# Low parts of six expert blocks by accumulating transfers, the second norm on POOL, and all shared steps parked for the slot loop

## The chip, the cores and the metric

One core of one Trainium2 chip. The time is device microseconds of one launch, the median of several runs; lower is better. Engine names are those of the profile: PE (TensorE), DVE (VectorE), ACT (ScalarE), POOL (GpSimd), SP (SyncE, which only issues transfers here).

## The reference, cut to what matters

1024 tokens of width 256 go through two layers, each with a layer norm ahead of it and a residual sum behind it.

- First layer: each token belongs to one of four experts by its id; an expert has one 256 x 256 context `c`, and the token gets `(silu(h c^T) * (h c^T)) c^T` of its own expert alone.
- Second layer: a gate picks the two best of eight experts per token by softmax; each expert is a gated two-step product with 176 hidden columns; besides, a shared expert with 352 hidden columns runs on every token. `out = x + w1*e1(h) + w2*e2(h) + shared(h)`.

All products have full float32 accuracy in effect: every operand is split into a high part that TensorE takes exactly (fp32r) and a low part, and three of the four products of parts are summed.

## The kernel before, in words

Every engine runs its own list of instructions in the order in which it is written by hand; semaphores tie the lists together. A wait holds up everything behind it on its engine.

**Stage 1, the pair loop.** Tokens are gathered sorted by expert (POOL, L349). A loop of `PAIRS` = 11 steps (plus two to drain) takes one tile of 128 tokens and one expert each: `apply_a` (ACT) normalises, `turn_ht` (PE) transposes, `ht_high`/`ht_low` (ACT/DVE) split, `up_a`, `turn_hid`, `down_a` (PE) are the products, and `add_result` (DVE) adds to the residual `xt`. While it runs, weights come in. There are 11 blocks: three of the shared expert (768 columns) and eight of the routed experts (1216 columns, 608 KB). For blocks 0 to 3 ACT makes the high part; for blocks 4 to 10 a transfer issued on POOL (`weights_cast`, L370) writes the rounded copy straight into `we_hi`, while SP loads the raw block into `w_raw`. POOL makes the low part of all eleven by a subtraction (`weights_lo`, L379).

**Second norm.** When the residual of two tiles is final, DVE takes their statistics (`norm_stats`, L697 and L699), POOL makes the scale and the shift of a group m of two tiles (`norm_2(m)`, L361, L354, L365), standing in POOL's list between the subtractions, and ACT applies them (`apply_2`, L505, inside ACT's list of the pair loop). `turn_2(m)` and `gate(m)` on PE, with `h2_high`/`h2_low`, make the transposed, split rows and the logits.

**Routing.** `choose` (DVE) picks two experts for the first six tiles and later for the last two; `count` (PE), `early_places`/`late_places`, `number_slots` (DVE), `number` (PE) and `number_rows` (DVE) give each token's place in 23 tiles of 128 rows, called slots, sorted by expert. POOL gathers the rows of each slot (L398) from a copy in HBM that SP stores.

**Shared expert.** 12 steps; `up(n)` is 12 matmuls, `hidden` multiplies, `hidden_hi`/`hidden_lo` split, and `down(q)` sums three steps into a result for two tiles. Steps 0 to 2 run in the pair loop (`AT_ONCE`), steps 3 to 9 before the slots, with their up results parked in SBUF, steps 10 and 11 among the slots; so do the downs 1 to 3.

**Slot loop.** 23 slots: `slot_turn`, `slot_products`, `hid_turn`, `slot_results` on PE with splits on ACT and DVE; POOL scatters each result (L404). PE's first wait of this stage asks for the experts' numbers and for all eleven low parts (`pe.wait_ge(w_los, BLOCKS)`). Then results are read back, combined (L992) and stored (L410).

Of the kernel before, what the change touches and what calls it, by code (L numbers as in the profile page):

```python
# [42 lines left out]
FILLERS = 5  # L43
# [5 lines left out]
WEAVE = 9  # L49
CAST = SHARED_TILES + 1  # L50

AT_ONCE, BEFORE_SLOTS = 3, 10
UPS_AMONG_SLOTS = {2: 10, 4: 11}
HIDDENS_AMONG_SLOTS = {1: 3, 2: 4, 3: 5, 6: 6, 7: 7, 8: 8, 11: 9, 12: 10, 13: 11}
DOWNS_AMONG_SLOTS = {5: 1, 10: 2, 15: 3}
UP_USES = [use for i in range(PAIRS + 2) for use in (("pair", i), ("shared", i - WEAVE))
           if use[1] in range(PAIRS if use[0] == "pair" else AT_ONCE)]
UP_USES += [("shared", n) for n in range(AT_ONCE, BEFORE_SLOTS)]
UP_USES += [use for i in range(TILES) for use in (("slot", i), ("shared", UPS_AMONG_SLOTS.get(i)))
            if use[1] is not None]  # L60
# [18 lines left out]
def build(nc, x, tok, ctx_t, gate_t, w_shared, w_expert, consts, eye, rows2, result_rows, out):  # L79
    with ExitStack() as ctx:  # L80
# [14 lines left out]
        for name, cols in CONSTS.items():  # L95
# [61 lines left out]
        sg = sb("sg", [P, 2, TG])  # L157
# [40 lines left out]
        source_row = sb("source_row", [P, TILES], I32)  # L198
        w_flat = w_raw[:, :, :].rearrange("p a n -> p (a n)")
# [3 lines left out]
        passed = f32(c_hi[0:1, :, :]).rearrange("p e n -> p (e n)")[:, 0:3 * EB * TILES].rearrange(  # L203
            "p (i h e) -> p i h e", i=TILES, h=3)
        halves = [w_flat[:, 2 * TG * k:2 * TG * k + 2 * TG] for k in range(TOP * NT * D // (2 * TG))]
        halves += [f32(c_hi[:, EA - 1, :])]
# [72 lines left out]

        def halves_of(n):  # L280
            return halves[n - AT_ONCE]

        def hidden_low_done(eng, n):

            if n < AT_ONCE:
                eng.wait_ge(hid_los, n + 1)
            else:
                eng.wait_ge(hid_los_dve, n - AT_ONCE + 1)
# [22 lines left out]
        def _(sp):  # L311
# [15 lines left out]
            for b in range(BLOCKS):  # L327
                load_weights(b)
            for m in range(GROUPS):
                store_rows(m)  # L330
            sp.wait_ge(w_los, BLOCKS)
# [10 lines left out]
        def _(pool):  # L342
# [39 lines left out]
            def hidden_lo(n):  # L382
                pool.wait_ge(hid_his, n + 1)
                if n >= SPLITS:
                    pool.wait_ge(downs, (n - SPLITS) // SHARED_TILES + 1)
                pool.tensor_tensor(h_lo[:, n % SPLITS, :], hb[:, n % 2, :], f32(h_hi[:, n % SPLITS, :]),
                                   ALU.subtract).then_inc(hid_los, 1)
# [68 lines left out]
        def _(act):  # L456
# [56 lines left out]
            def silu(n):  # L513
                act.wait_ge(ups, n + 1)
                if n < AT_ONCE:
                    if n >= 2:
                        act.wait_ge(hiddens, n - 1)
                    act.activation(sg[:, n % 2, :], up_of("shared", n)[:, 0:TG], ACT.Silu).then_inc(silus, 1)
                else:
                    if n == AT_ONCE:  # L520
                        act.wait_ge(w_los, BLOCKS)
                    act.activation(halves_of(n)[:, 0:TG], up_of("shared", n)[:, 0:TG], ACT.Silu).then_inc(silus, 1)
                    act.activation(halves_of(n)[:, TG:2 * TG], up_of("shared", n)[:, TG:2 * TG],
                                   ACT.Copy).then_inc(up_copied, 1)
# [27 lines left out]
            for i in range(PAIRS + 2):  # L552
                if i + 2 < PAIRS:
                    apply_a(i + 2)
                if 1 <= i < PAIRS:
                    silu_a(i)
                if i + 2 < PAIRS:
                    ht_high(i + 2)
                if 1 <= i < PAIRS + 1:
                    hidta_high(i - 1)  # L560
                for m in range(LAST):
                    if i == 2 * m + 7:
                        apply_2(2 * m)
                        apply_2(2 * m + 1)
                    if i == 2 * m + 8:
                        h2_high(m)
                if 0 <= i - WEAVE - 1 < AT_ONCE:
                    hidden_hi(i - WEAVE - 1)
                if 0 <= i - WEAVE < AT_ONCE:
                    silu(i - WEAVE)  # L570
            apply_2(NT - 2)
            apply_2(NT - 1)
            shared_copy(0)
            h2_high(LAST)
            silu(3)
            silu(4)
            exponents(0, EARLY, 0)
            for n in range(5, BEFORE_SLOTS):
                silu(n)
# [27 lines left out]
            for i in range(TILES + 2):  # L607
# [6 lines left out]
                if i in UPS_AMONG_SLOTS:  # L614
                    silu(UPS_AMONG_SLOTS[i])
# [13 lines left out]
        def _(dve):  # L629
# [220 lines left out]
            def past(a, b, h, begins):  # L850
                return dve.tensor_tensor(
                    passed[:, a:b, 0:h, :], view["slot_no"][0:1, a:b].unsqueeze(2).unsqueeze(3).broadcast_to(
# [8 lines left out]
            def late_experts():  # L861
# [7 lines left out]
                                       passed[:, FIRST:TILES, :, :].rearrange("p i h e -> p i (h e)"), AX_X, ALU.add))  # L869
# [18 lines left out]
            def hidden(n):  # L888
                if n < AT_ONCE:
                    dve.wait_ge(silus, n + 1)  # L890
                    halves = sg[:, n % 2, :], up_of("shared", n)[:, TG:2 * TG]
                else:
                    dve.wait_ge(up_copied, n - AT_ONCE + 1)
                    halves = halves_of(n)[:, 0:TG], halves_of(n)[:, TG:2 * TG]
                if n >= 2:
                    dve.wait_ge(hid_his, n - 1)
                    hidden_low_done(dve, n - 2)
                dve.tensor_tensor(hb[:, n % 2, :], *halves, ALU.mult).then_inc(hiddens, 1)

            def hidden_low(n):  # L900
                dve.wait_ge(hid_his, n + 1)
                if n >= SPLITS:
                    dve.wait_ge(downs, (n - SPLITS) // SHARED_TILES + 1)
                dve.tensor_tensor(h_lo[:, n % SPLITS, :], hb[:, n % 2, :], f32(h_hi[:, n % SPLITS, :]),
                                  ALU.subtract).then_inc(hid_los_dve, 1)
# [21 lines left out]
            for i in range(PAIRS + 2):  # L927
# [16 lines left out]
                for m in range(LAST):  # L944
                    if i == 2 * m + 8:
# [5 lines left out]
                if 0 <= i - WEAVE < AT_ONCE:  # L951
                    hidden(i - WEAVE)


            choose(0, EARLY)
# [45 lines left out]
            for i in range(TILES + 1):  # L1001
# [10 lines left out]
                if i == 4:  # L1012
                    add_shared(0)
# [9 lines left out]
        def _(pe):  # L1023


            def up_free(kind, n):
                at = UP_USES.index((kind, n))
                if at >= 2:
                    before, m = UP_USES[at - 2]
                    if before == "shared" and m >= AT_ONCE:  # L1030
                        pe.wait_ge(up_copied, m - AT_ONCE + 1)
                    else:
                        pe.wait_ge(hids_a if before == "pair" else hiddens if before == "shared" else slot_hid, m + 1)
# [138 lines left out]
            def down(q):  # L1172
# [3 lines left out]
                for g in range(SHARED_TILES):  # L1176
                    n = SHARED_TILES * q + g
                    hidden_low_done(pe, n)
# [17 lines left out]
            for i in range(PAIRS + 2):  # L1196
# [6 lines left out]
                if i < FILLERS:  # L1203
                    warm_up(3)
                for m in range(LAST):
                    if i == 2 * m + 8:
                        turn_2(m)
                    if i == 2 * m + 9:
                        gate(m)
                if 0 <= i - WEAVE < AT_ONCE:  # L1210
                    up(i - WEAVE)
                if i >= 2:
                    down_a(i - 2)
            gate(2)
            down(0)
# [13 lines left out]
            pe.wait_ge(w_los, BLOCKS)  # L1229
# [70 lines left out]
            slot_turn(0)  # L1300
            slot_turn(1)
            for i in range(TILES + 2):
                if i < TILES:
                    slot_products(i)
                if i == 0:
                    number(EARLY, NT, 1)
# [6 lines left out]
                if i in UPS_AMONG_SLOTS:  # L1313
                    up(UPS_AMONG_SLOTS[i])
# [72 lines left out]
```

## Time and profile before

| | us |
|---|---|
| median of 3 runs (lowest to highest) | 170.32 (170.19 to 170.73) |
| the profiled execution: its time, its span | 170.05, 168.2 |
| busy PE / DVE / ACT / POOL | 128.0 / 99.8 / 74.6 / 106.5 |
| moved in all by transfers | 22.43 MB, 133 GB/s over the span |

The profiled execution's time is 1.85 us more than its span, for what lies around the first and last instruction. The busy shares are averages over stages with different limits. Stages, from the span's start: head to 14, pair loop 14 to 62, routing and shared steps 62 to 85, slots 85 to 149, read-back and stores 149 to 168.

### The profile page before, as it was taken

What the parts mean: (1) busy time and instruction counts of PE and PEld (TensorE: products, weight loads), DVE (VectorE), ACT (ScalarE), POOL (GpSimd) and SP (SyncE); (2) the same over time, 40 slices, a digit from 0 to 9 for tenths busy, and PEclk for the clock granted to TensorE, in tenths of its full rate; (3) what the DMA queues carried; (4) which work ended last, traced back from release to release, by engine and by line L of the source; (5) the groups of instructions that cost most, each with busy time, mean ns of one, the idle gap of its engine ahead of it and who ended that gap; (6) DMA issues with size and microseconds to landing.
All of it is one profiled execution on the core that took longest, in us unless ns stands there. A gap on an engine that the chain in (4) does not pass through costs nothing.

```text
span 168.2 us, 3302 instructions
## 1 busy us (share of the span) xinstructions
PE 128.0 (76%) x903; PEld 113.1 (67%) x903; DVE 99.8 (59%) x352; ACT 74.6 (44%) x202; POOL 106.5 (63%) x114
## 2 busy tenths in 40 slices
PE   4994799992499966998568999999999999930000
PEld 1442578991398955897457999999999999820000
DVE  1797587594366477297838574395395287419500
ACT  4575546570626250634212555674675555510000
POOL 1078889999978399002716777777776244567740
PEclk9999569998589997899965999999999999985555
DMA  4973267999982020200322342333433010192620
GB/s 154 366 284 97 65 179 211 396 418 324 384 243 84 0 66 0 66 0 0 97 62 62 98 125 77 113 91 100 109 86 115 30 64 13 26 324 72 237 94 0
DMA packets 9969, 22.43 MB, mean 133 GB/s; under 512 B 2046, under 2 KB 5374, under 8 KB 9952
## 3 DMA queue, kind: packets, MB, share of 16 engines
q0 software_dynamic: 3984, 11.58, 22.0%
q1 hardware_dynamic: 5264, 10.10, 17.5%
q10 hardware_dynamic: 704, 0.55, 1.0%
q8 instruction: 9, 0.15, 0.4%
q14 instruction: 8, 0.07, 0.1%
HBM read 18.02 MB, written 5.11 MB: 137 GB/s over the span
## 4 chain that ended last, share of the span: by engine, by line
PE 51%; POOL 22%; DVE 8%; DMA 6%; issue 5%; ACT 3%; POOLq 1%; ACTq 0%; DVEq 0%
POOL we_lo L379 10%; PE up L1263 5%; PE up L1267 5%; PE up L1264 5%; PE down_bank L1291 4%; PE down_bank L1292 3%; PE down_bank L1295 3%; PE up L1162 2%; PE logits L1249 2%; POOL xt L349 2%; DMA w_raw<-result_rows 2%; POOL rstd L354 2%; PE up L1164 2%; PE up L1168 2%; POOL ws_lo L379 2%
## 5 line engine op out<-in xcount | busy, mean ns | idle before, releaser
L398 POOL DMA_INDIRECT hn<-rows,source_row x23 | 23.1, 1003 | 21.5 <-DVE source_row L847 15.1
L404 POOL DMA_INDIRECT result_rows<-hm,result_row x18 | 18.0, 1001 | 13.2 <-ACT hm L603 9.8
L379 POOL TENSOR_TENSOR we_lo<-w_raw,we_hi 128x1216 fp32r<-128x1216 f32 x8 | 22.2, 2789 | 0.1
L976 DVE TENSOR_TENSOR w_raw<-up,sg_a 128x176 f32<-128x176 f32 x23 | 7.8, 340 | 16.0 <-ACT sg_a L591 15.6
L1037 PE MATMUL acc<-ones_b 128*128 128x512 bf16 x45 | 15.5, 496 | 1.1 <-POOL power L345 1.1
L1263 PE MATMUL up<-we_hi,ht_hi 128*128 x46 | 16.0, 350 | 0.0
L1264 PE MATMUL up<-we_lo,ht_hi 128*128 x46 | 15.5, 337 | 0.0
L1291 PE MATMUL down_bank<-we_hi,hidt_hi 128*128 x46 | 13.5, 315 | 1.0 <-ACT hm L603 1.0
L349 POOL DMA_INDIRECT xt<-x,nat x8 | 8.0, 1006 | 9.1 <-DVE nat L663 7.4
L1162 PE MATMUL up<-h_hi,ws_hi 128*128 128x256 f32 x48 | 13.0, 294 | 0.4 <-POOL we_lo L379 0.4
L591 ACT ACTIVATE sg_a<-up 128x176 f32<-128x176 f32 x23 | 7.3, 318 | 12.2 <-PE up L1267 12.2
L1164 PE MATMUL up<-h_hi,ws_lo 128*128 128x256 f32 x48 | 12.3, 279 | 0.0
L1292 PE MATMUL down_bank<-we_lo,hidt_hi 128*128 x46 | 12.0, 282 | 0.0
L1267 PE MATMUL up<-we_hi,ht_lo 128*128 x46 | 11.8, 339 | 0.0
L1070 PE MATMUL ht_bank<-ident,hm 128*128 128x128 f32 x22 | 5.3, 330 | 7.6 <-ACT hm L481 7.6
L992 DVE SCALAR_TENSOR_TENSOR xt<-w_raw,weight,xt 128x256 f32<-128x256 f32 x16 | 7.2, 482 | 5.6 <-DMA w_raw<-result_rows 5.3
L505 ACT ACTIVATE hn<-xt,shift,rstd 128x256 f32<-128x256 f32 x8 | 4.4, 593 | 13.7 <-POOL shift L365 13.7
L410 POOL DMA_INDIRECT out<-xt,nat x8 | 8.2, 1027 | 2.7 <-DVE xt L992 2.1
L1037 PEld LDWEIGHTS acc<-ones_b 128*128 128x128 bf16 x45 | 5.1, 119 | 6.8 <-issue 3.8
L1291 PEld LDWEIGHTS down_bank<-we_hi,hidt_hi 128*128 128x128 f32 x46 | 8.7, 189 | 1.5 <-issue 1.5
L1249 PE MATMUL logits<-ident,hn 128*128 128x128 f32 x30 | 6.5, 302 | 4.2 <-DVE ht_lo L969 4.1
L603 ACT ACTIVATE hm<-down_bank 128x256 f32<-128x256 f32 x18 | 6.9, 385 | 6.0 <-PE down_bank L1295 5.7
(201 smaller groups left out, 432.0 us busy)
## 6 DMA issues: line engine op xcount, KB each, us to landing
w_raw<-w_expert SPq DMA_DIRECT2D x8, 608.0 KB, 5.8
we_hi<-w_expert POOLq DMA_DIRECT2D x7, 608.0 KB, 5.9
w_raw<-result_rows SPq DMA_DIRECT2D x4, 384.0 KB, 5.0
w_raw<-w_shared SPq DMA_DIRECT2D x3, 384.0 KB, 6.2
hn<-ctx_t SPq DMA_DIRECT2D x4, 256.0 KB, 4.5
rows<-hn SPq DMA_DIRECT2D x4, 256.0 KB, 2.1
hn<-rows,source_row POOLq DMA_INDIRECT x23, 2.8
result_rows<-hm,result_row POOLq DMA_INDIRECT x18, 2.7
```

Of the source, the lines that this page charges most:

```text
L349: pool.indirect_dma_start(xt[:, j, :], None, x, bass.IndirectOffsetOnAxis(nat[:, j:j + 1], 0)).then_inc(x_in[j], 16)
L379: pool.tensor_tensor(block_lo(b), w_raw[:, b % RAW, 0:cols], f32(block_hi(b)), ALU.subtract).then_inc(w_los, 1)
L398: pool.indirect_dma_start(slot_in[:, i % SLOT_INS, :], None, rows2, bass.IndirectOffsetOnAxis(source_row[:, i:i + 1].bitcast(U32), 0)).the ...
L404: pool.indirect_dma_start(result_rows, bass.IndirectOffsetOnAxis(result_row[:, i:i + 1].bitcast(U32), 0), slot_out[i % SLOT_OUTS], None, b ...
L1037: pe.matmul(acc[:, :], ones_b[:, :], ones_b[:, :].unsqueeze(1).broadcast_to([P, 512 // P, P]), start=True, stop=True)
L1162: pe.matmul(dst, ws_hi[:, g, w], h2_hi[:, k, cols], start=(half == 0 and k == 0), stop=False, skip_group_check=True)
L1164: pe.matmul(dst, ws_lo[:, g, w], h2_hi[:, k, cols], start=False, stop=False, skip_group_check=True)
L1263: pe.matmul(dst, rows_hi, w(we_hi, k), start=(k == 0), stop=False)
L1264: pe.matmul(dst, rows_hi, w(we_lo, k), start=False, stop=False)
L1267: mm = pe.matmul(dst, slot_lo[:, i % 2, P * k:P * k + P], w(we_hi, k), start=False, stop=(k == KD - 1))
L1291: pe.matmul(dst, hi[:, P * k:P * k + P], w(we_hi, k), start=(k == 0), stop=False)
L1292: pe.matmul(dst, hi[:, P * k:P * k + P], w(we_lo, k), start=False, stop=False)
```

## The change

Five parts.

1. Only blocks 0 to 4 (`SUMMED` = 5) are loaded raw and subtracted on POOL. For blocks 5 to 10 ACT writes the negated high part into `we_lo` (`negate`, five of them in the pair loop's steps 8 to 12, one after it), and a transfer issued on POOL adds the raw block onto it (`weights_sum`). PE's wait ahead of the slots asks for all six sums.
2. The second norm is applied by POOL, in `norm_2` itself; the shift and ACT's `apply_2` are gone.
3. No shared step runs in the pair loop; all 12 ups run before the slots and are parked by ACT (`park`), and all hidden steps and four downs run among the slots. Low parts of hidden steps are all made by DVE.
4. The order on PE around this: `turn_2` and `gate` one place later in the pair loop and behind `down_a`; `gate(LAST)` before `count(0, EARLY)`; `number(EARLY, NT)` before `slot_turn(1)` in place of after the first slot's products.
5. PE's filler matmuls run in three steps of the pair loop in place of five.

```diff
-FILLERS = 5
+FILLERS = 3
+SUMMED = CAST + 1
+NEGATED_AT = {8: 0, 9: 1, 10: 2, 11: 3, 12: 4}
-HIDDENS_AMONG_SLOTS = {1: 3, 2: 4, 3: 5, 6: 6, 7: 7, 8: 8, 11: 9, 12: 10, 13: 11}
-DOWNS_AMONG_SLOTS = {5: 1, 10: 2, 15: 3}
+HIDDENS_AMONG_SLOTS = {1: 0, 2: 1, 3: 2, 5: 3, 6: 4, 7: 5, 9: 6, 10: 7, 11: 8, 13: 9, 14: 10, 15: 11}
+DOWNS_AMONG_SLOTS = {5: 0, 9: 1, 13: 2, 17: 3}
@@ POOL
                 for t in range(a, b):
-                    pool.tensor_scalar(shift[:, 1, t:t + 1], mv[:, 1, t, 0:1], rstd[:, 1, t:t + 1], -1.0,
-                                       ALU.mult, ALU.mult).then_inc(shifts[1], 1)
+                    pool.tensor_scalar(hn[:, t, :], xt[:, t, :], mv[:, 1, t, 0:1], rstd[:, 1, t:t + 1],
+                                       ALU.subtract, ALU.mult).then_inc(normed[1], 1)
+            def weights_sum(b):
+                pool.wait_ge(negated, b - SUMMED + 1)
+                pool.dma_start(block_lo(b), w_expert[b - SHARED_TILES], accum_op=ALU.add).then_inc(sums_in, 16)
...
-            for b in range(2, 6):
+            for b in range(2, SUMMED):
                 weights_lo(b)
                 weights_cast(CAST + b)
             norm_2(0)
-            weights_cast(BLOCKS - 1)
-            weights_lo(6)
-            weights_lo(7)
+            for b in range(CAST + SUMMED, BLOCKS):
+                weights_cast(b)
+            pool.memset(hid_s[:, :, IB:FB * P], 0.0).then_inc(hid_zero, 1)
             norm_2(1)
-            weights_lo(8)
-            hidden_lo(0)
             norm_2(2)
-            weights_lo(9)
-            weights_lo(10)
-            pool.memset(hid_s[:, :, IB:FB * P], 0.0).then_inc(hid_zero, 1)
-            hidden_lo(1)
-            hidden_lo(2)
+            for b in range(SUMMED, SUMMED + 3):
+                weights_sum(b)
             norm_2(3)
+            for b in range(SUMMED + 3, BLOCKS):
+                weights_sum(b)
@@ ACT
+            def park(n):
+                act.wait_ge(ups, n + 1)
+                if n == 0:
+                    act.wait_ge(w_los, SUMMED)
+                    act.wait_ge(resid, PAIRS)
+                act.activation(halves[n][:, 0:TG], up_of("shared", n)[:, 0:TG], ACT.Silu)
+                act.activation(halves[n][:, TG:2 * TG], up_of("shared", n)[:, TG:2 * TG], ACT.Copy).then_inc(up_copied, 1)
+            def negate(b):
+                act.wait_ge(cast_in[b - CAST], 16)
+                act.activation(block_lo(b), f32(block_hi(b)), ACT.Copy, scale=-1.0).then_inc(negated, 1)
...
+                if i in NEGATED_AT:
+                    negate(SUMMED + NEGATED_AT[i])
+            for b in range(SUMMED + len(NEGATED_AT), BLOCKS):
+                negate(b)
+            h2_high(LAST - 1)
             h2_high(LAST)
+            for n in range(STEPS):
+                park(n)
+                if n == 1:
+                    exponents(0, EARLY, 0)
@@ PE
+            gate(LAST - 1)
             turn_2(LAST)
-            up(3)
+            up(0)
+            up(1)
+            gate(LAST)
             count(0, EARLY, 0)
-            gate(LAST)
-            for n in range(4, 8):
+            for n in range(2, 7):
                 up(n)
             number(0, EARLY, 0)
-            up(8)
+            for n in range(7, 10):
+                up(n)
             count(EARLY, NT, 1)
-            up(9)
+            for n in range(10, STEPS):
+                up(n)
             pe.wait_ge(experts_ready, 1)
-            pe.wait_ge(w_los, BLOCKS)
+            pe.wait_ge(w_los, SUMMED)
+            pe.wait_ge(sums_in, 16 * (BLOCKS - SUMMED))
```

## Rows read from the trace of the kernel before

**Rows 1.** The page's chain that ended last, shares of the span by line.
```profile
POOL we_lo L379 10%; PE up L1263 5%; PE up L1267 5%; PE up L1264 5%; PE down_bank L1291 4%; PE down_bank L1292 3%; PE down_bank L1295 3%; PE up L1162 2%; PE logits L1249 2%; POOL xt L349 2%; DMA w_raw<-result_rows 2%; POOL rstd L354 2%; PE up L1164 2%; PE up L1168 2%; POOL ws_lo L379 2%
```
**Rows 2.** Waits: who waited for whom, us in total, times, longest.
```profile
ACT hn L505 <- POOL shift L365: 13.7, 4, 6.0
```
**Rows 3.** Timeline of POOL: start, us, line, form, count [idle before it].
```profile
36.58 0.56 POOL L370 DMA_DIRECT2D we_hi<-w_expert  x1
...
40.55 0.23 POOL L361 TENSOR_SCALAR var_eps<-mv 128x2 f32<-128x2 f32 x1
...
41.69 0.50 POOL L365 TENSOR_SCALAR shift<-mv,rstd 128x1 f32<-128x1 f32 x2
...
58.87 5.51 POOL L379 TENSOR_TENSOR we_lo<-w_raw,we_hi 128x1216 fp32r<-128x1216 f32 x2
...
66.01 0.22 POOL L361 TENSOR_SCALAR var_eps<-mv 128x2 f32<-128x2 f32 x1
```
**Rows 4.** Windows: stretch, its length, busy of each engine, clock, DMA share, GB/s.
```profile
32.00:38.60 6.60, 6.60 (x57) 6.38 (x55) 5.53 (x18) 3.78 (x11) 6.56 (x5) 1.00 1.05 402
38.60:43.60 5.00, 0.16 (x2) 0.00 (x0) 1.02 (x4) 1.61 (x4) 4.70 (x8) 0.75 1.01 345
...
71.68:77.23 5.55, 5.55 (x51) 5.51 (x50) 5.08 (x27) 2.11 (x7) 0.00 (x0) 1.00 0.00 0
85.30:92.00 6.70, 5.52 (x24) 4.78 (x25) 3.57 (x14) 1.44 (x5) 2.58 (x3) 0.51 0.17 49
102.71:104.92 2.21, 2.21 (x22) 2.21 (x20) 1.53 (x5) 0.73 (x3) 1.85 (x2) 1.00 0.22 72
100.00:145.00 45.00, 45.00 (x347) 44.41 (x346) 26.66 (x77) 26.46 (x82) 28.68 (x28) 1.00 0.27 77
```
**Rows 5.** Lines of POOL by form: count | busy us, mean ns | idle before.
```profile
L379 POOL TENSOR_TENSOR we_lo<-w_raw,we_hi 128x1216 fp32r<-128x1216 f32 x8 | 22.2, 2789 | 0.1
L370 POOL DMA_DIRECT2D we_hi<-w_expert x7 | 4.1, 591 | 0.0
L386 POOL TENSOR_TENSOR h_lo<-hb,h_hi 128x256 fp32r<-128x256 f32 x3 | 2.2, 735 | 0.7 <-ACT h_hi L530 0.7
L365 POOL TENSOR_SCALAR shift<-mv,rstd 128x1 f32<-128x1 f32 x8 | 2.0, 264 | 0.4
```
**Rows 6.** Lines of ACT by form.
```profile
L500 ACT ACTIVATE hidt_hi<-hidt_bank 128x256 fp32r<-128x256 f32 x11 | 4.2, 386 | 1.0 <-PE hidt_bank L1096 0.9
...
L473 ACT ACTIVATE ws_hi<-w_raw 128x384 fp32r<-128x384 f32 x6 | 2.8, 516 | 0.4 <-DMA w_raw<-w_shared 0.3
...
L473 ACT ACTIVATE we_hi<-w_raw 128x608 fp32r<-128x608 f32 x2 | 1.3, 702 | 0.5 <-DMA w_raw<-w_expert 0.5
```
**Rows 7.** Timeline of ACT, the high part of the third group of two tiles.
```profile
60.55 0.60 ACT L510 ACTIVATE h_hi<-ht_bank 128x512 fp32r<-128x512 f32 x1 [0.17 <-PE ht_bank L1114]
```
**Rows 8.** Timeline of DVE, the steps of the routing.
```profile
63.02 0.26 DVE L751 TENSOR_REDUCE logit<-logits 128x48 f32<-128x96 f32 x1
...
69.88 0.69 DVE L744 TENSOR_TENSOR h_lo<-ht_bank,h_hi 128x512 fp32r<-128x512 f32 x1 [3.51 <-ACT h_hi L510]
70.98 0.17 DVE L808 TENSOR_SCALAR n_early<-counts 128x8 int32<-128x8 f32 x1 [0.40 <-PE counts L1135]
...
77.74 0.17 DVE L844 TENSOR_REDUCE number<-counts 128x5 f32<-128x10 f32 x1 [0.63 <-PE counts L1146]
...
80.45 0.17 DVE L827 TENSOR_TENSOR beyond<-counts,room 128x8 int32<-128x8 f32 x1 [0.21 <-PE counts L1135]
...
84.79 0.42 DVE L969 TENSOR_TENSOR ht_lo<-logits,ht_hi 128x256 fp32r<-128x256 f32 x1
...
90.76 0.24 DVE L871 TENSOR_SCALAR expert<-passed_i 1x18 int32<-1x18 int32 x1
```
**Rows 9.** Timeline of PE, the first hidden transpose of the slots.
```profile
91.23 0.69 PE L1276 MATMUL ht_bank<-ident,w_raw 128*128 128x128 f32 x2
```
**Rows 10.** Transfers by issue: queue, count, KB each, us to landing.
```profile
we_hi<-w_expert POOLq DMA_DIRECT2D x7, 608.0 KB, 5.9
```

More of the change, by code:

```diff
@@ L48 @@
 READ_BACK = ((0, EARLY // 2), (EARLY // 2, EARLY), (EARLY, NT))
-WEAVE = 9
 CAST = SHARED_TILES + 1
-AT_ONCE, BEFORE_SLOTS = 3, 10
-UPS_AMONG_SLOTS = {2: 10, 4: 11}
-HIDDENS_AMONG_SLOTS = {1: 3, 2: 4, 3: 5, 6: 6, 7: 7, 8: 8, 11: 9, 12: 10, 13: 11}
-DOWNS_AMONG_SLOTS = {5: 1, 10: 2, 15: 3}
[L56 to L60, printed above, removed]
+SUMMED = CAST + 1
+NEGATED_AT = {8: 0, 9: 1, 10: 2, 11: 3, 12: 4}
+HIDDENS_AMONG_SLOTS = {1: 0, 2: 1, 3: 2, 5: 3, 6: 4, 7: 5, 9: 6, 10: 7, 11: 8, 13: 9, 14: 10, 15: 11}
+DOWNS_AMONG_SLOTS = {5: 0, 9: 1, 13: 2, 17: 3}
+UP_USES = [(kind, i) for kind, n in (("pair", PAIRS), ("shared", STEPS), ("slot", TILES)) for i in range(n)]
 CONSTS = dict(before=P, iota_r=P, thr=EA + 1, p8=1, tval=NT, tile_m=NT, e_no=EA - 1, pair_no=PAIRS, p_no=1, p_neg=1,
@@ L201, in build @@
         begun = sb("begun", [1, 3, EB])
-        passed = f32(c_hi[0:1, :, :]).rearrange("p e n -> p (e n)")[:, 0:3 * EB * TILES].rearrange(
-            "p (i h e) -> p i h e", i=TILES, h=3)
+        passed = f32(c_hi[0:1, 0, 0:3 * EB * (TILES - FIRST)]).rearrange("p (i h e) -> p i h e", h=3, e=EB)
         halves = [w_flat[:, 2 * TG * k:2 * TG * k + 2 * TG] for k in range(TOP * NT * D // (2 * TG))]
-        halves += [f32(c_hi[:, EA - 1, :])]
+        halves += [f32(c_hi[:, e, :]) for e in range(1, EA)] + [last_half[:, :]]
         z = [f32(c_lo[:, q, :]) for q in range(GROUPS)]
@@ L249, in build @@
         g_his, g_los = sem("g_his"), sem("g_los")
-        ups, silus, hiddens, hid_his, hid_los, downs = (
-            sem(n) for n in ("ups", "silus", "hiddens", "hid_his", "hid_los", "downs"))
-        hid_los_dve = sem("hid_los_dve")
+        ups, hiddens, hid_his, hid_los, downs = (sem(n) for n in ("ups", "hiddens", "hid_his", "hid_los", "downs"))
         up_copied, shared_copied = sem("up_copied"), sem("shared_copied")
+        negated, sums_in = sem("negated"), sem("sums_in")
         cast_in = [sem(f"cast_in{b}") for b in range(CAST, BLOCKS)]
@@ L325, in store_rows @@
                              hn[:, 2 * m:2 * m + 2, :]).then_inc(rows_out, 16)
-            for b in range(BLOCKS):
+            for b in range(SUMMED):
                 load_weights(b)
@@ L560, in _ @@
                     hidta_high(i - 1)
[L561 to L565, printed above, removed]
-                        h2_high(m)
[L567 to L573, printed above, removed]
-            h2_high(LAST)
[L575 to L579, printed above, removed]
+                for m in range(LAST - 1):
+                    if i == 2 * m + 9:
+                        h2_high(m)
+                if i in NEGATED_AT:
[3 more added lines that the diff above has]
+            h2_high(LAST - 1)
+            h2_high(LAST)
+            for n in range(STEPS):
+                park(n)
+                if n == 1:
+                    exponents(0, EARLY, 0)
             def slot_copy(i):
@@ L888, in hidden @@
             def hidden(n):
[L889 to L894, printed above, removed]
+                dve.wait_ge(up_copied, n + 1)
                 if n >= 2:
                     dve.wait_ge(hid_his, n - 1)
-                    hidden_low_done(dve, n - 2)
-                dve.tensor_tensor(hb[:, n % 2, :], *halves, ALU.mult).then_inc(hiddens, 1)
+                    dve.wait_ge(hid_los, n - 1)
+                dve.tensor_tensor(hb[:, n % 2, :], halves[n][:, 0:TG], halves[n][:, TG:2 * TG],
+                                  ALU.mult).then_inc(hiddens, 1)
             def hidden_low(n):
@@ L943, in _ @@
                     hidta_low(i - 1)
-                for m in range(LAST):
-                    if i == 2 * m + 8:
+                for m in range(LAST - 1):
+                    if i == 2 * m + 9:
                         h2_low(m)
@@ L950, in _ @@
                     norm_stats(1, i - EA - 1)
-                if 0 <= i - WEAVE < AT_ONCE:
-                    hidden(i - WEAVE)
+            h2_low(LAST - 1)
             choose(0, EARLY)
@@ L1029, in up_free @@
                     before, m = UP_USES[at - 2]
[L1030 to L1033, printed above, removed]
+                    pe.wait_ge(hids_a if before == "pair" else up_copied if before == "shared" else slot_hid, m + 1)
             def warm_up(n):
@@ L1300, in _ @@
             slot_turn(0)
+            number(EARLY, NT, 1)
             slot_turn(1)
```

58 lines of the change are left out of this document (9 added, 49 removed).

## The prediction, made before the change was run

> **What bounds the kernel now.** I read the chain of waits first. Its largest line is POOL's subtraction for the low parts, 10% of the span, in a kernel whose products are on PE [rows 1]. The waits say who suffered: ACT's apply of the second norm waited 13.7 us in four places for POOL's shift, 6.0 us in one of them [rows 2]. POOL's timeline says why. It is free of the fifth block at 36.58 + 0.56 = 37.14, subtracts the sixth, and comes to `norm_2(0)` at 40.55 only; the last two subtractions start at 58.87 and `norm_2(3)` at 66.01 [rows 3]. The windows show the price on PE: full until 38.6, then 0.16 us of work in 5.0 us; a later hole, ahead of the slots, is followed by 6.7 us at the lower of the two clock levels (0.51 granted, 1.2 GHz) [rows 4]. From 100 to 145 PE is busy throughout at 2.4 GHz while DVE has 59% and ACT 59% [rows 4]. So up to the slots a chain through POOL, ACT and DVE sets the time, and in the slots PE does. The change works on the first.
>
> **Part by part, on the clock of the profiled execution.** I build the new time of one event after the other and compare.
>
> *POOL up to `norm_2(0)`.* Nothing changes before 37.14. Then `norm_2(0)` comes at once; the statistics of tiles 0 and 1 were there, since two more pair steps had run by 38.6 [rows 3, 4]. Its first apply starts 41.69 - 40.55 = 1.14 later [rows 3], at 38.3. A POOL `tensor_scalar` over 256 columns isn't in the trace: at least the one-column form, 0.26, at most the two-input form over 256 columns, 0.74 [rows 5]; one input less, so I take 0.6, and 1.2 for two. Normalised rows stand at 39.5. ACT loses eight applies and POOL eight shifts; both only help.
>
> *Pair loop.* Before, PE stood from 38.6 to 43.6 because the apply stood ahead of the next pair's work in ACT's list. Now the pair's work is not behind it; only `turn_2(0)`, at the end of step 8, waits for 39.5, which PE reaches at about 39.6 with 1.1 us of step 8 left at 38.6. Two fillers less let PE come earlier and wait: worth nothing here, between 0 and 1 us gained if the norm is quicker, up to 1 us lost if the clock falls.
>
> *The negations are the new load in this stretch.* ACT over 1216 columns: two rows give a slope of (702 - 516) / 224 = 0.83 ns per column, so 702 + 608 x 0.83 = 1.21 us, between 0.70 (half the columns) and 1.40 (two halves) [rows 6]. Behind the wait for step 9's product (about 40.9) ACT has two SiLUs and three hidden copies (5 x 0.386), three `h2_high` (3 x 0.60) and five negations (6.05): 9.8 us without a gap, so the third `h2_high` ends at 50.7 [rows 6, 7]. PE needs less: four steps at 1.85 (57 matmuls, 16 to a step, in 6.6 us) plus turns and gates, about 49 [rows 4]. So ACT sets this step, with 0.7 to 1.4 per negation (-2.5 to +1.0 for the end). Behind a negation waits the next pair's SiLU, by up to 1 us, inside that sum.
>
> *Choice.* From the end of the third `h2_high` (60.55 + 0.60) to `choose` at 63.02 it took 1.87 [rows 7, 8]: low part and gate. Now 50.7 + 1.87 = 52.6, **10.4 us earlier**.
>
> *To the counts.* `choose` took until 69.88 - 3.51 = 66.37, so 3.35; then DVE waited for `norm_2(3)`'s rows [rows 8]. Now `norm_2(3)` stands behind three sum issues on POOL. An issue of a cast takes 0.59 [rows 5]; for an accumulating one I take that, bounds 0.3 and 1.2 (twice, as it has a second source), since a row that shows it is missing. Last residual about 49, three issues done by then or by 50.5, plus 1.14 and 1.2: 52.9 at the latest, when PE is through with the third gate and turns the last group. Ups 0 and 1 (5.55 / 4 = 1.39 each [rows 4]) fill PE until about 56. DVE: choice until 55.95, low part, then the last gate, now ahead of the count. 69.88 to 70.98 was 1.10 [rows 8]; with a gate of 0.9 in it 2.0. Places start at 57.95, **13.0 earlier**.
>
> *To the late places.* 70.98 to 77.74 took 6.76, PE having a gate and four ups in it [rows 8]; now five ups, 0.5 more: 65.2, 12.5 earlier. 77.74 to 80.45 took 2.71 with the choice of the last tiles ending it; now PE stands in three ups, 4.17, and a count: 69.7, **10.75 earlier**. The two ups that were among the slots are thus partly on the path here, 1.8 us. From 80.45 to 84.79 DVE is alone, 4.34 [rows 8]: 74.05. PE has done ups 10 and 11 by 72.5 and waits.
>
> *Into the slots.* From 84.79 the old path went through the first product, the late numbers, the experts at 90.76, and the hidden transpose at 91.23, 6.44 [rows 8, 9]. With `number` ahead of the product the late chain runs beside it; PE's first two products at the low clock, which that hole brings again, take until 79.4. So 79.4 against 91.23, **11.8 earlier**. If the clock holds, 12.9.
>
> *Slot loop.* Two ups go (2 x 1.39), one down comes (2.21) [rows 4]: 0.57 less. Three more hidden and low steps on DVE and ACT are 2 to 3 us in a stretch where both are idle for 18 of 45 us [rows 4]; on PE's path they would cost that. The tail is not touched.
>
> *The sums themselves.* Six transfers of 608 KB, 0.62 MB. SP's six raw loads go, so the bytes from HBM stay, but later. Three are issued at about 48.5, three by 54, with nothing else large moving. PE asks for all at 72.5: 24 us for six, 4.0 us each. A plain one, at the 402 GB/s of the busiest window, is 1.55 us [rows 4]; the longest reading is that they go one behind the other at a cast's 5.9 us to landing [rows 10]: 35 us, 11.4 too late. Each also reads its destination, so I take twice the plain one, 3.1: 18.6 us, done at 67 and hidden. Below that, at 1.55, nothing is gained.
>
> **Sum.** 11.8 + 0.57 = 12.4 earlier. 170.05 - 12.4 = 157.65 for the profiled execution, whose time lies 0.27 under the median of 170.32: **157.9**. Lowest: ACT 2.5 and the clock ahead of the slots 1.1 better, 154.3. Highest: ACT 1.0, slow issues 1.2 worse, 160.1. Own range 154 to 160.5.
>
> **Rivals.**
>
> *A. The sums bind, slower than before.* The adding transfer is an operation the trace doesn't have. If it is served in small pieces, each waiting for the read of its destination, a block may take 8 us where a copy takes 1.55. Six end at 48.5 + 48 = 96.5, PE's wait takes the place of POOL's, and the slots start 24 us later than forecast: 182. It decides from (12.4 + 24) / 6 = 6.1 us a block. For it: no such row, six in one queue, and casts took 5.9 to land. Against it: those 5.9 were under 345 to 402 GB/s of other traffic [rows 4, 10], which is gone.
>
> *B. The sums come a little late, still faster.* At 4 to 6 us a block they end between 72.5 and 84.5: 158 to 170. The first gathers of slot rows are issued on POOL's queue behind them at about 66, and if they can't overtake, they land after the last sum plus their own 2 to 3 us, so this starts at 3.5 us a block already. The Trainium skill (DMA: Bandwidth & Descriptors, section "Queues, rings and completion order") says that each transfer engine takes descriptors of a queue in ring order, which is this case; no run here shows it yet.
>
> *C. The clock falls earlier.* PE's waits for ACT around 46 to 51 are holes of 1 to 2 us after light work; if they bring 1.2 GHz as the hole ahead of the slots did, the two ups, the turn and the last gate take twice their 4 us, of which some 2.7 reach the count: 160.6, and with negations of 1.4 us and slow issues 162.8.
>
> *D. No gain.* If the issue of a sum holds POOL until the transfer has drained, 4 us or more each, `norm_2(3)` comes 12 us later and the gain is used up: 168 to 171. Against it: seven casts were issued at 0.59 each on queues full of traffic [rows 4, 5].
>
> **How the numbers follow.** Forecast 0.52, C 0.15, B 0.13, A 0.15, D 0.05. A measurement here tells 0.3%, 0.5 us, from no change. Faster takes forecast, C, B and a fifth of D less B's slowest end: 0.79; same 0.03; slower is A and most of D: 0.18. The range of 154 to 170 leaves out A and a little at the low end. The likeliest case's own range is 154 to 160.5.
>
> **What would show it.** In the profile after: no 5 us hole on PE near 39; six ACT rows of 1.2 us writing `we_lo`; `norm_2(3)` near 50 with applies of 0.6; the first `logit` row near 52.6, `n_early` near 58, `number` at 65, `beyond` at 70, the first hidden transpose near 79; sums landing before 70. The forecast is wrong if PE's first slot turn is released by a transfer, if a sum's issue takes over 1.2 us, or if the logits come after 56.

## The result: 162.57 us against 170.92, and the profile after

Ten runs of each: the changed kernel 162.57 us (161.27 to 163.92), the kernel before 170.92 (169.45 to 174.74). The ratio of the runs is 0.953, 95% interval 0.949 to 0.957: faster by 8.3 us. Ratios here and below leave out runs in which the chip was in its slower state; medians take all runs. The forecast was 157.9, with a range of 154 to 170: the direction and the range hold, the size is a third short, 8.3 in place of 12.4. The likeliest case's own range, 154 to 160.5, does not hold; 162.6 lies in the part of the range that was there for rival B. The profiled execution took 161.54 us with a span of 159.4, so 3.9 us more than the 157.65 worked out for it. The question of this study is where these 3.9 us are.

First the page's chain of the changed kernel, to be held against [rows 1], and the waits on POOL's apply (who waited for whom: us in total, times, longest):

```profile
PE up L1220 5%; PE up L1224 5%; PE up L1221 5%; POOL hn L350 5%; POOL xt L334 4%; POOL rstd L339 4%; POOL we_lo L364 4%; PE up L1118 3%; PE up L1120 3%; PE down_bank L1248 3%; PE up L1124 3%; PE down_bank L1252 3%; PE down_bank L1249 3%; DMA w_raw<-result_rows 2%; POOL ws_lo L364 2%
```
```profile
PE ht_bank L1070 <- POOL hn L350: 3.6, 2, 2.1
```

POOL's subtraction has sunk from 10% to 4%, but a new line of POOL stands in the chain, the apply of the second norm (`hn`, L350), with 5%, and PE waits for it in place of ACT [rows 2]. POOL's timeline of the changed kernel (start, us, line, form), against [rows 3]:

```profile
36.95 0.27 POOL L346 TENSOR_SCALAR var_eps<-mv 128x2 f32<-128x2 f32 x1
37.30 0.73 POOL L339 TENSOR_TENSOR rstd<-var_eps,power 128x2 f32<-128x2 f32 x1
38.13 2.45 POOL L350 TENSOR_SCALAR hn<-xt,mv,rstd 128x256 f32<-128x256 f32 x2
...
47.93 2.43 POOL L350 TENSOR_SCALAR hn<-xt,mv,rstd 128x256 f32<-128x256 f32 x2
50.32 2.74 POOL L370 DMA_DIRECT2D we_lo<-w_expert  x3
52.10 1.23 POOL L346 TENSOR_SCALAR var_eps<-mv 128x2 f32<-128x2 f32 x1
53.42 0.72 POOL L339 TENSOR_TENSOR rstd<-var_eps,power 128x2 f32<-128x2 f32 x1
54.24 2.44 POOL L350 TENSOR_SCALAR hn<-xt,mv,rstd 128x256 f32<-128x256 f32 x2
```

`norm_2(0)` starts at 36.95 as forecast (37.14), but two applies take 2.45 us, not 1.2. Three issues of a sum take 2.74, 0.91 each in place of 0.59. The last group's rows stand at 56.7 where 52.9 was forecast. How these 3.8 us add up follows from the row at which DVE had the last statistics ready:

```profile
51.14 0.18 DVE L665 BATCH_NORM_AGGREGATE mv<-stat 128x2 f32<-128x6 f32 x1
```

They stood at 51.3, about 0.8 later than the forecast has room for. POOL came to them at 53.1 only, 1.7 later, since the apply of the third group and three issues stood ahead (the row at 52.10 overlaps the last issue; the chain puts its work at 53.06). Its own apply then took 1.25 more than reckoned.

DVE's steps of the routing, against [rows 8] (in this order the first row of the choice, of the places, of the numbers and of the late places), and PE's first hidden transpose of the slots, against [rows 9]:

```profile
55.29 0.26 DVE L717 TENSOR_REDUCE logit<-logits 128x48 f32<-128x96 f32 x1 [1.97 <-PE logits L1081]
...
63.14 0.17 DVE L774 TENSOR_SCALAR n_early<-counts 128x8 int32<-128x8 f32 x1 [3.94 <-PE counts L1091]
...
70.62 0.17 DVE L810 TENSOR_REDUCE number<-counts 128x5 f32<-128x10 f32 x1 [1.35 <-PE counts L1102]
...
74.91 0.17 DVE L793 TENSOR_TENSOR beyond<-counts,room 128x8 int32<-128x8 f32 x1 [1.81 <-PE counts L1091]
...
78.95 0.42 DVE L930 TENSOR_TENSOR ht_lo<-logits,ht_hi 128x256 fp32r<-128x256 f32 x1
```
```profile
83.19 0.44 PE L1233 MATMUL ht_bank<-ident,w_raw 128*128 128x128 f32 x2 [0.80 <-DVE w_raw L937]
```

Against the forecast the choice is 2.7 late (52.6), the places 5.2 (57.95), the numbers 5.4 (65.2), the late places 5.2 (69.7), the first hidden transpose 3.8 (79.4). So the loss arises before 63 and 1.4 of it comes back ahead of the slots. At the places DVE had been idle for 3.94, waiting for PE's count, where the forecast had DVE's own list end last. PE's waits in this stretch were these:

```profile
40.64 0.66 PE L1070 MATMUL ht_bank<-ident,hn 128*128 128x128 f32 x4 [2.11 <-POOL hn L350]
...
49.08 0.35 PE L1034 MATMUL down_bank<-c_hi,hidt_hi 128*128 x1 [1.46 <-DVE xt L704]
...
53.38 0.59 PE L1081 MATMUL logits<-g_hl,h_hi 128*128 128x16 f32 x2 [1.41 <-DVE h_lo L710]
...
56.73 1.12 PE L1070 MATMUL ht_bank<-ident,hn 128*128 128x128 f32 x4 [1.48 <-POOL hn L350]
```

The first and the last turn (L1070) wait for POOL's apply. Behind the last turn PE has two ups and the gate, and only then the count. The windows (length, busy of PE, PEld, DVE, ACT, POOL, granted clock, DMA share, GB/s), against [rows 4]:

```profile
36.00:40.00 4.00, 2.52 (x20) 2.15 (x19) 3.86 (x13) 2.62 (x6) 3.77 (x6) 1.00 0.51 165
...
48.00:52.00 4.00, 2.89 (x18) 2.52 (x18) 2.64 (x7) 3.14 (x3) 4.00 (x5) 0.81 0.18 58
52.00:56.00 4.00, 1.88 (x8) 1.78 (x8) 1.36 (x8) 0.60 (x1) 3.81 (x6) 0.50 0.95 150
56.00:60.00 4.00, 3.27 (x16) 3.27 (x17) 2.35 (x19) 0.60 (x1) 3.32 (x4) 0.50 1.06 212
60.00:64.00 4.00, 4.00 (x43) 4.00 (x43) 0.76 (x5) 1.45 (x5) 0.00 (x0) 0.91 1.03 221
...
80.00:84.00 4.00, 3.21 (x19) 2.37 (x19) 3.22 (x12) 1.69 (x5) 3.04 (x3) 1.00 0.22 66
```

The 5 us hole of PE near 39 has shrunk to the 2.1 us ahead of 40.64. From 52 to 60 PE has the lower clock (0.50, 1.2 GHz), after holes that follow one another since 47.6; that is rival C, though DVE's rows and POOL's end these holes and not ACT's. At 80 to 84 the clock is 1.00, where the kernel before had 0.51: that is the 1.1 us that the forecast gave as its better case. The transfers carry 212 to 221 GB/s with the engines' share at 1.03 to 1.06; a share of 1.05 gave 402 in [rows 4]. The sums' issues and the casts (count, KB each, median us to landing), against [rows 10]:

```profile
we_hi<-w_expert POOLq DMA_DIRECT2D x7, 608.0 KB, 4.2
we_lo<-w_expert POOLq DMA_DIRECT2D x6, 608.0 KB, 12.8
```

### The profile page after: what moved, and what is told of

It is laid out like the page before. It is cut to its first block, busy times and chain, and to the rows that moved or that the text cites. A ratio compares the mean times of both kernels' runs of the same rounds, so it can differ in the third digit from the quotient of the medians.

```text
span 159.4 us, 3279 instructions
## 1 busy us (share of the span) xinstructions
PE 123.1 (77%) x897; PEld 109.3 (69%) x897; DVE 99.0 (62%) x355; ACT 77.6 (49%) x203; POOL 101.6 (64%) x111
## 4 chain that ended last, share of the span: by engine, by line
PE 50%; POOL 25%; issue 6%; DVE 6%; DMA 6%; DVEq 1%; POOLq 1%; ACT 1%; ACTq 0%
PE up L1220 5%; PE up L1224 5%; PE up L1221 5%; POOL hn L350 5%; POOL xt L334 4%; POOL rstd L339 4%; POOL we_lo L364 4%; PE up L1118 3%; PE up L1120 3%; PE down_bank L1248 3%; PE up L1124 3%; PE down_bank L1252 3%; PE down_bank L1249 3%; DMA w_raw<-result_rows 2%; POOL ws_lo L364 2%
## 5 line engine op out<-in xcount | busy, mean ns | idle before, releaser
L1220 PE MATMUL up<-we_hi,ht_hi 128*128 x46 | 15.1, 330 | 0.0
L1221 PE MATMUL up<-we_lo,ht_hi 128*128 x46 | 14.8, 322 | 0.0
L993 PE MATMUL acc<-ones_b 128*128 128x512 bf16 x39 | 13.9, 516 | 1.1 <-POOL power L330 1.1
L1118 PE MATMUL up<-h_hi,ws_hi 128*128 128x256 f32 x48 | 13.6, 303 | 0.0
L1120 PE MATMUL up<-h_hi,ws_lo 128*128 128x256 f32 x48 | 13.1, 294 | 0.0
L1224 PE MATMUL up<-we_hi,ht_lo 128*128 x46 | 11.2, 324 | 0.0
L350 POOL TENSOR_SCALAR hn<-xt,mv,rstd 128x256 f32<-128x256 f32 x8 | 9.8, 1227 | 0.4
L1124 PE MATMUL up<-h_lo,ws_hi 128*128 128x256 f32 x48 | 10.0, 291 | 0.0
L1118 PEld LDWEIGHTS up<-h_hi,ws_hi 128*128 128x128 f32 x48 | 9.9, 207 | 0.0
L1120 PEld LDWEIGHTS up<-h_hi,ws_lo 128*128 128x128 f32 x48 | 9.8, 205 | 0.0
```

Of the source, the lines that this page charges most:

```text
L350: pool.tensor_scalar(hn[:, t, :], xt[:, t, :], mv[:, 1, t, 0:1], rstd[:, 1, t:t + 1], ALU.subtract, ALU.mult).then_inc(normed[1], 1)
L993: pe.matmul(acc[:, :], ones_b[:, :], ones_b[:, :].unsqueeze(1).broadcast_to([P, 512 // P, P]), start=True, stop=True)
L1118: pe.matmul(dst, ws_hi[:, g, w], h2_hi[:, k, cols], start=(half == 0 and k == 0), stop=False, skip_group_check=True)
L1120: pe.matmul(dst, ws_lo[:, g, w], h2_hi[:, k, cols], start=False, stop=False, skip_group_check=True)
L1124: mm = pe.matmul(dst, ws_hi[:, g, w], h2_lo[:, k, cols], start=False, stop=(k == KD - 1), skip_group_check=True)
L1220: pe.matmul(dst, rows_hi, w(we_hi, k), start=(k == 0), stop=False)
```

## The experiments

All times are medians; the ratios are to the kernel before on the same chip, with 95% intervals. The changed kernel was run again beside the first three below. A cost is called hidden where nobody waits for it.

**The changed kernel again.** 

> The changed kernel itself, as the base on the same chip: 161.5 to 162.6, ratio to the kernel before about 0.953.

162.58 us, 0.956 (0.950 to 0.962).

**Apply on ACT (part 2 undone).**

```diff
-pool.tensor_scalar(hn[:, t, :], xt[:, t, :], mv[:, 1, t, 0:1], rstd[:, 1, t:t + 1], ALU.subtract, ALU.mult)
+pool.tensor_scalar(shift[:, 1, t:t + 1], mv[:, 1, t, 0:1], rstd[:, 1, t:t + 1], -1.0, ALU.mult, ALU.mult)
@@ ACT, pair loop
+                if i == 8:  apply_2(0); apply_2(1)
+                if i == 10: apply_2(2); apply_2(3)
...
+            apply_2(4); apply_2(5)       # behind the loop
...
+            apply_2(6); apply_2(7)       # behind h2_high(LAST - 1)
```

> Part 2 of the change alone is undone: POOL makes the shift again (two columns of 0.25 us) and ACT applies the second norm, 0.59 us a tile; everything else as changed. Theory (the gain fell 3.9 us short because POOL's apply takes 1.23 us a tile where 0.6 was reckoned, with the sums' issue and the low clock behind it): rows of the last group stand at about 54 in place of 56.7, the time falls from about 161.5 to 158-159.5. Rival (POOL's apply is hidden, the six negations on ACT set the stretch): no gain, within 0.5 us, or 1 us slower, as ACT carries eight applies more.

159.68 us, 0.940 (0.933 to 0.946): 2.9 us faster than the changed kernel. In POOL's timeline the last group now takes two shifts of 0.25 in place of two applies, and ends 4.5 us earlier; in DVE's the places start 2.0 earlier than in the first profile of the changed kernel (3.3 earlier than in its second, 64.44):

```profile
51.65 0.51 POOL L350 TENSOR_SCALAR shift<-mv,rstd 128x1 f32<-128x1 f32 x2
```
```profile
61.15 0.17 DVE L789 TENSOR_SCALAR n_early<-counts 128x8 int32<-128x8 f32 x1 [3.87 <-PE counts L1106]
```

ACT, which carries both the negations and the applies here, doesn't set the time; the rival falls. Part 2 of the change cost time.

**One operation in POOL's apply.**

```diff
-xt[:, t, :], mv[:, 1, t, 0:1], rstd[:, 1, t:t + 1], ALU.subtract, ALU.mult
+xt[:, t, :], mv[:, 1, t, 0:1], None, ALU.subtract
```

> POOL's apply of the second norm does one operation (subtract the mean) in place of two; the scale is left out of the computation, so the rows are not normalised and the routing is another. It measures the disputed instruction by itself. If POOL's time goes by the two operations and their two column operands, a tile takes about 0.7 us in place of 1.23, the last rows stand 2 us earlier or more, and the time falls by 1.5 to 3 us. If it goes by the elements, 1.1 to 1.2 us stay and the time stays.

160.94 us, 0.941 (0.929 to 0.953). The instruction itself, of POOL's lines by form (count | busy us, mean ns), in the changed kernel and here:

```profile
L350 POOL TENSOR_SCALAR hn<-xt,mv,rstd 128x256 f32<-128x256 f32 x8 | 9.8, 1227 | 0.4
```
```profile
L350 POOL TENSOR_SCALAR hn<-xt,mv 128x256 f32<-128x256 f32 x8 | 7.3, 929 | 0.4
```

Neither guess was right: one operation costs 0.93 us, the second 0.30 more. Even with one operation it is slower than POOL's two-input subtraction of the same size, 0.735 [rows 5], the row that the prediction took for an upper bound. The last rows come 1.7 us earlier (55.0) and the time is 1.6 lower, but the interval overlaps the changed kernel's.

**Fillers against the low clock.**

```diff
+                if i == PAIRS + 1: warm_up(6)     # ahead of down_a
+            warm_up(6)
             gate(LAST - 1)
+            warm_up(12)
             turn_2(LAST)
```

> Filler matmuls without use (6, 6 and 12) are put into the three holes of PE ahead of the last pair's second product, of the third gate and of the last turn; nothing else changes. Theory: the granted clock stays at 1.0 from 50 to 60, the last turn and ups 0 and 1 take 3.4 us in place of 5.3, and the time falls by 1.5 to 2.2 us, to 159.3-160. Rival (the low clock lies beside another wait): no change, or up to 1 us slower by the fillers themselves.

161.68 us, 0.948 (0.940 to 0.957). Windows with the fillers, and of the changed kernel's second run:

```profile
54.00:56.00 2.00, 2.00 (x14) 1.36 (x15) 0.99 (x11) 0.00 (x0) 1.81 (x4) 1.00 0.79 126
56.00:58.00 2.00, 1.65 (x9) 0.61 (x7) 1.62 (x15) 0.00 (x0) 2.00 (x3) 1.00 1.03 204
```
```profile
54.00:56.00 2.00, 1.56 (x8) 1.46 (x7) 0.37 (x3) 0.00 (x0) 1.81 (x4) 0.50 0.94 158
56.00:58.00 2.00, 0.32 (x2) 0.32 (x3) 1.90 (x22) 0.00 (x0) 2.00 (x3) 0.50 1.01 202
...
58.00:60.00 2.00, 2.00 (x11) 2.00 (x10) 0.60 (x2) 0.60 (x1) 2.00 (x3) 0.50 1.05 212
```

The clock stays at 1.00, and DVE's places start at 62.44 against 64.44 in that second run: the 2.0 us are in the trace up to PE's last product, which ends 2.0 earlier too. From the last group's rows to the places it is 4.6 us here, against 6.8 in that second run and 6.5 in the first, so the difference doesn't come from earlier rows. The read-back behind PE's last product was longer in this execution, and of the time only 0.9 us shows, inside the noise. That the low clock costs 2 us of the routing is shown; that it costs 2 us of the time is not.

**The last norm group ahead of all sums.**

```diff
-            for b in range(SUMMED, SUMMED + 3): weights_sum(b)
             norm_2(3)
-            for b in range(SUMMED + 3, BLOCKS): weights_sum(b)
+            for b in range(SUMMED, BLOCKS): weights_sum(b)
```

> The three sums that stand ahead of the last norm group in POOL's list move behind it, nothing else. Theory: the last group's rows come 1.3 us earlier, but the six sums, served at about 3.5 us a block, then end at about 76-77, the slot gathers behind them in the same queue land near 79, and the time is within 1 us of the changed kernel's, at 161-163, with PE's first slot turn released by a transfer. Rival (the sums have 6 us to spare and gathers overtake them): 1.3 us faster, about 160.2.

164.89 us (162.49 to 166.13), 0.960 (0.950 to 0.969). The places start earlier, at 61.85, and still nothing is won. The window, the landing of the slot gathers (us from issue: least, median, most) and PE's first slot turn, which reads the first gather's rows, say why:

```profile
74.00:78.00 4.00, 2.51 (x22) 2.30 (x20) 3.36 (x20) 1.49 (x5) 1.89 (x2) 1.00 1.02 248
```
```profile
DMA to landing us min/median/max: 2.7/3.3/9.0
```
```profile
80.59 0.66 PE L1204 MATMUL logits<-ident,hn 128*128 128x128 f32 x2 [4.09 <-issue]
```

The sums hold the transfer engines until about 77, and the first gather, issued at 70.20, takes 9.0 us to land in place of 2.7; PE stands for 4.09 us and starts the turn at 80.59, where the second run of the changed kernel has it at 78.94. The first gather did not overtake the sums. The Trainium skill (DMA: Bandwidth & Descriptors, section "Queues, rings and completion order") says, where it treats the queues of SP and ACT, that each transfer engine takes the descriptors of a queue in ring order; for POOL's queue this trace agrees, with 9.0 us. That the order within the queue is the reason is not shown, since SP's store of rows, on another queue, lands late beside the sums too (up to 11.8 us in the changed kernel). Whichever it is, what rival B feared does happen, and lies close: in the changed kernel the sums end at about 71.7 and the first gather goes out at 71.5.

**Plain transfers in place of adding ones.**

```diff
-pool.dma_start(block_lo(b), w_expert[b - SHARED_TILES], accum_op=ALU.add)
+pool.dma_start(block_lo(b), w_expert[b - SHARED_TILES])
```

> The six adding transfers become plain casts of the raw block onto the low part, so the low parts of six experts hold the whole weight in place of the rest; all waits and issues stay. Theory (sums are hidden in the changed kernel, though each costs about twice a copy): transfers run at 340-400 GB/s where the sums ran at 215, all six end by about 65 in place of 71.7, issues take about 0.6 in place of 0.9 us, and the time is within 1 us of the changed kernel's, 160.7-161.6. Rival (the sums' service sets the slots' start): 2 us or more faster.

161.85 us, 0.948 (0.942 to 0.955): the changed kernel's time. One window, and the issue (ns: least, median, most):

```profile
58.00:62.00 4.00, 4.00 (x21) 4.00 (x20) 1.14 (x5) 1.11 (x3) 0.28 (x1) 0.50 1.07 380
```
```profile
L370 POOL DMA_DIRECT2D we_lo<-w_expert x6: 535/544/626, 51.3 to 57.7; - x6
```

The adding transfers run at 212 to 221 GB/s where the plain ones reach 380 in this window, 1.7 to 1.8 times as long, near the factor 2 of the prediction, and an issue costs 0.91 against 0.56. The slower service is hidden in the changed kernel. The issues are not clearly so: three of them stand on POOL ahead of the last norm group, and here the last rows come 1.0 and the places 0.7 earlier than in the changed kernel's second run (56.7 and 63.73 against 57.6 and 64.44); the time is 0.7 lower, inside the noise.

**Sums issued earlier (2, 2 and 2).**

```diff
             norm_2(1)
+            for b in range(SUMMED, SUMMED + 2): weights_sum(b)
             norm_2(2)
-            for b in range(SUMMED, SUMMED + 3): weights_sum(b)
+            for b in range(SUMMED + 2, SUMMED + 4): weights_sum(b)
             norm_2(3)
-            for b in range(SUMMED + 3, BLOCKS): weights_sum(b)
+            for b in range(SUMMED + 4, BLOCKS): weights_sum(b)
```

> The sums alone are issued earlier: two behind norm group 1, two behind group 2, two behind group 3, in place of three and three behind groups 2 and 3. Theory: one issue less (0.9 us) ahead of the last group's rows and the queue empty by about 67: 0.7 to 1.5 us faster than the changed kernel. Rival (neither the issues nor the queue matter): same within 0.5 us.

161.82 us, 0.950 (0.935 to 0.965). The expected 0.7 to 1.5 can't be told from nothing here; this stays open. The profile gives a reason: two issues now stand ahead of the third group's apply, where POOL is on the path as well. That apply starts at 48.60 in place of 47.93, and the last rows come at 56.4 in place of 56.7.

**Five filler steps (part 5 undone).** `FILLERS = 5`.

> Part 5 alone undone: fillers in five steps of the pair loop. The prediction cost the two left out at nothing (0 to 1 us gained, up to 1 lost): PE reaches the first turn of the second layer later by about 1.2 us but still before its rows, which come at 40.6; time within 0.7 us of the changed kernel. Rival (the fillers hold the clock or the pace): 1 us or more to either side.

162.26 us, 0.951 (0.942 to 0.961): the same, as costed.

**Part 1 alone, and all but part 1.** In the first the kernel before gets `negate` and `weights_sum` in the changed kernel's places and nothing else; in the second the changed kernel gets POOL's eleven subtractions back in the old places.

> The kernel before with part 1 alone: six low parts by negation on ACT and an adding transfer, POOL's subtractions of blocks 5 to 10 gone; second norm applied on ACT, shared steps woven into the pair loop, fillers and order as before. Theory (POOL's subtractions ahead of the second norm set the old time, and part 1 is what frees it): norm groups come when their statistics do, the last near 59-61 in place of 66, and the time falls by 4 to 7 us, to 163.5-166.5. Rival (the gain is parts 2 to 5, which take shared work and applies out of the pair loop): within 1.5 us of before, as six negations load ACT.

> The changed kernel without part 1: all eleven blocks raw-loaded and subtracted on POOL in the old places, parts 2 to 5 kept. Theory: POOL carries 16.7 us of subtractions and 9.8 us of applies in front of the last norm group, whose rows come at about 67-68; ups all wait behind them, and the time is slower than before, 170.5 to 174. Rival (parts 2 to 5 carry the gain): 163 to 167.

Part 1 alone: 167.79 us, 0.980 (0.971 to 0.989). All but part 1: 174.20, 1.021 (1.016 to 1.027). In POOL's timeline of the latter the old subtractions and the new applies stand in a row ahead of the last group:

```profile
57.66 2.43 POOL L350 TENSOR_SCALAR hn<-xt,mv,rstd 128x256 f32<-128x256 f32 x2
60.05 5.45 POOL L364 TENSOR_TENSOR we_lo<-w_raw,we_hi 128x1216 fp32r<-128x1216 f32 x2
...
66.78 2.48 POOL L350 TENSOR_SCALAR hn<-xt,mv,rstd 128x256 f32<-128x256 f32 x2
```

The parts don't add up: -2.0% and +2.1% come to nothing, and the whole change gives -4.7%. Part 1 alone only moves the bound. POOL then waits for the statistics of the last group and comes to it at 61.19, against 66.01 before [rows 3] and about 53.1 with all parts:

```profile
61.19 0.22 POOL L364 TENSOR_SCALAR var_eps<-mv 128x2 f32<-128x2 f32 x1 [0.64 <-DVE mv L714]
```

What is between 53 and 61 is, by the lists, the shared work in the pair loop, which part 3 takes out; neither part 3 nor the new order on PE (part 4) was run alone, so this is argued and not shown. Of the 4.8 us by which POOL comes earlier to the last group, 2.4 reach the places (68.62 against 70.98 before [rows 8]). Why part 1 alone reached 2% and not the expected 2.6 to 4.3 was not followed further.

**All findings together.** Apply on ACT, sums 2, 2 and 2, `up(0)` ahead of the third gate and `up(1)` behind the last turn, fillers in the holes left.

```diff
+                if i == PAIRS + 1: warm_up(6)
...
+            up(0)
             gate(LAST - 1)
+            warm_up(3)
             turn_2(LAST)
-            up(0)
             up(1)
+            warm_up(6)
             gate(LAST)
```

> The changed kernel with the second norm applied on ACT, up 0 ahead of the third gate and up 1 behind the last turn, fillers (6, 3, 6) in the three holes of PE that remain, and the sums issued 2, 2 and 2 behind norm groups 1, 2 and 3. Theory: the last rows at about 54, the count near 59, the clock at 1.0 from 47 on, and the sums ended by 67, so that gathers find the queue empty: 156 to 158. Rival (with the sums' queue or ACT's list as the next bound): 159 to 160, as with the apply on ACT alone.

157.33 us, 0.921 (0.916 to 0.927): faster than both kernels. DVE's places and the window:

```profile
58.41 0.17 DVE L791 TENSOR_SCALAR n_early<-counts 128x8 int32<-128x8 f32 x1 [1.85 <-PE counts L1108]
```
```profile
54.00:58.00 4.00, 4.00 (x35) 3.35 (x34) 2.46 (x22) 1.94 (x6) 0.00 (x0) 1.00 1.06 230
```

The places start at 58.4, 0.5 from the forecast's 57.95, and the time is 0.6 from its 157.9: with the apply off POOL and the clock up, the chain runs at about the forecast's times. That it does so to half a us is in part luck, since the apply stands on another engine than in the forecast and the order of the ups and sums is another too. How much of the 5 us each edit carries is known only for the apply; the others together carry some 2.3 beyond it. The next thing behind the sums shows as well:

```profile
67.92 1.09 POOL L381 DMA_INDIRECT hn<-rows,source_row  x1 [14.13 <-DMA rows<-hn]
```

POOL's first gather waits here for SP's store of the last rows, which takes 14.2 us to land (2.1 at the median before, up to 11.8 in the changed kernel, where the gather comes later still). PE did not wait for it yet in this execution.

## Why the prediction was right, and where its size was off

- *What bounds.* Right. Freeing POOL ahead of the second norm is needed for the gain: without part 1 the rest is 2.1% slower than before. Part 1 alone gives 2.0 of the 4.7%.
- *Start of `norm_2(0)`.* 37.14 forecast, 36.95 measured.
- *POOL's apply.* The mis-sized term. 0.6 was taken within bounds of 0.26 and 0.74; it takes 1.23. The upper bound came from another operation of the same size, which was no bound. Eight of them are 5.0 us more on POOL, 1.25 a group. The last group's 1.25 is all on the path, and the third group's, with the issues, makes POOL come 1.7 late to the last statistics: rows at 56.7 in place of 52.9. With the apply on ACT 2.9 us came back.
- *Negations.* 1.21 forecast, 1.22 measured, and hidden in this trace. The pair loop's end was taken as ACT's, 9.8 us without a gap. ACT had two gaps there, both waiting for PE:

```profile
46.95 0.39 ACT L480 ACTIVATE hidt_hi<-hidt_bank 128x256 fp32r<-128x256 f32 x1 [1.00 <-PE hidt_bank L1052]
...
52.01 0.60 ACT L485 ACTIVATE h_hi<-ht_bank 128x512 fp32r<-128x512 f32 x1 [0.87 <-PE ht_bank L1070]
```

PE itself had waited 2.11 for POOL's first apply and came to the first turn at 40.64 in place of 39.6, and 1.46 for DVE's residual ahead of 49.08. The third `h2_high` ended at 52.6 in place of 50.7, and with the gate at the lower clock the choice came 2.7 late.
- *Issue of a sum.* 0.59 taken, bounds 0.3 and 1.2; 0.91 measured, 1.0 more for the three ahead of the last group.
- *The last wait at the count.* Taken as DVE's choice, with PE through its ups at 56. It was PE's: the last turn at 56.73, two ups, most of them at the lower clock, and the gate.
- *Clock.* Rival C, given 0.15, is in the profile: 0.50 from 52 to 60, with about 2 us on the routing (2.7 was its price). Its worst case of 162.8 is near the measured 162.6 by luck: the negations of 1.4 us in it didn't come, and the apply isn't in it. The fall ahead of the slots, which the forecast kept in its sum, didn't come, and gave 1.1 back.
- *Sums.* 3.1 us a block taken, about 3.5 measured (50.6 to 71.7 for six). Hidden, as forecast, but in part by luck: 3.5 a block is where rival B was said to start, with gathers issued at about 66. The routing was 5 us late as well, so the first gather went out at 71.5 and met the sums' end.
- *Fillers, slot loop, tail.* As costed: fillers the same within noise; from the first hidden transpose to the span's end 76.2 us after, 77.0 before, 0.8 less where 0.57 was forecast.

## What to carry to other kernels

An upper bound from a row of the same size must be a row of the same operation too; where none exists, the range should be wider than the neighbours. When an engine is relieved because it stands on the path, count what the same change gives back to it: here POOL lost 16.7 us of subtractions and got 9.8 us of applies and 5.4 us of issues, and moving the applies to an engine with room was worth another 2.9 us. A transfer made hidden by slack should be checked against what queues behind it, here the gathers and the store of the rows, not only against who waits for it.

## What the runs showed that was not expected

- POOL's `tensor_scalar` over 128 x 256 float32 takes 1.23 us with two operations and 0.93 with one, more than its two-input `tensor_tensor` of that size (0.735); ACT does the same apply in 0.59.
- The lower clock follows the same hole in one execution and not in another. Behind PE's hole of 2.1 us near 39 the granted clock of the changed kernel stays at 1.00 in the first profile and is 0.50 in the second run's, where the hole is 2.06 (windows, first and second):

```profile
42.00:44.00 2.00, 1.86 (x17) 1.62 (x14) 1.53 (x4) 1.96 (x4) 1.81 (x3) 1.00 0.87 247
```
```profile
42.00:44.00 2.00, 2.00 (x11) 2.00 (x11) 1.11 (x3) 1.55 (x4) 1.81 (x4) 0.50 0.91 236
```

The second run's places start 1.3 later (64.44). So two profiles that differ by about 1 us at a step can be the same kernel, and the runs of fillers and of plain transfers, which have this early fall too, are compared with the second run above. The hole of 1.5 us from 47.6 to 49.1 in the first profile was followed by 0.50 from 50.5 on.
